# Routing gate worked inside the mixer's steps, in groups of two sequences, with the mixer's residual on VectorE

**Trace summary.** How to read it: one execution, slowest core, us unless ns; L and a number is a source line. 1 busy time by engine, 2 the same in 40 slices (tenths; PEclk the granted TensorE clock), 3 DMA queues, 4 the chain that set the end, 5 groups by cost and what they waited for, 6 DMA issues and landing times. The chain is left out here.

```text
span 1630.6 us, 31518 instructions
## 1 busy us (share of the span) xinstructions
PE 1099.8 (67%) x9300; PEld 718.8 (44%) x9301; DVE 965.9 (59%) x2372; ACT 788.8 (48%) x1732; POOL 909.9 (56%) x971
## 2 busy tenths in 40 slices
PE   1788888888768888578018066625220099999996
PEld 1333333343323333267008034425220078888885
DVE  2888887888768887467763288857213033333332
ACT  1477776777657777311304076644011045454552
POOL 1456555566436563343015367765777547677776
PEclk7899999999889999755559598865555599999998
DMA  4533333343224442264005311401223134444443
GB/s 104 159 92 87 96 87 88 96 107 96 77 58 106 92 99 77 82 213 146 5 27 129 63 33 33 131 7 52 75 74 109 60 41 66 60 66 62 67 65 38
DMA packets 101238, 131.37 MB, mean 81 GB/s; under 512 B 23442, under 2 KB 72658, under 8 KB 97410
## 3 DMA queue, kind: packets, MB, share of 16 engines
q0 software_dynamic: 40608, 44.17, 16.8%
q1 hardware_dynamic: 52466, 72.62, 14.3%
q10 hardware_dynamic: 8032, 12.93, 2.2%
HBM read 65.79 MB, written 63.33 MB: 79 GB/s over the span
## 5 line engine op out<-in xcount | busy, mean ns | idle before, releaser
L551 DVE TENSOR_REDUCE mx<-psS 128x2 f32<-128x768 f32 (+3 forms) x384 | 387.7, 1041 | 123.9 <-PE psS L442 118.0
L622 ACT ACTIVATE probs<-psE 128x512 f32<-128x512 f32 (+2 forms) x768 | 351.9, 524 | 129.4 <-PE psE L456 126.1
L344 POOL TENSOR_SCALAR_AFFINE_SELECT probs<-probs 128x512 f32<-128x512 f32 x256 | 161.1, 639 | 256.4 <-ACT probs L622 256.3
L2079 POOL DMA_INDIRECT out<-ex_y,ex_xg x144 | 223.7, 1554 | 110.6 <-DVE ex_y L2061 83.2
L456 PE MATMUL psE<-qop,kop 63*128 63x512 bf16 (+3 forms) x1024 | 188.4, 310 | 53.4 <-ACT probs L622 28.0
L468 PE MATMUL psY<-probs,vaug 128*32 128x512 f32 (+3 forms) x2048 | 171.3, 454 | 10.1 <-POOL probs L344 10.1
L1723 POOL DMA_INDIRECT expert_tab<-gt_table_rows,gt_idx x128 | 123.6, 966 | 43.4 <-issue 37.6
L442 PE MATMUL psS<-kop,qop 61*128 61x128 bf16 (+3 forms) x1024 | 142.9, 309 | 0.0
L2061 DVE TENSOR_SCALAR ex_y<-ex_psY,ex_wc 128x128 f32<-128x128 f32 x144 | 43.9, 346 | 152.7 <-DMA out<-ex_y,ex_xg 93.7
L437 PE MATMUL psS<-maskq,spread 64*128 64x128 bf16 (+2 forms) x1536 | 116.5, 226 | 15.3 <-DVE mx L551 15.2
L2010 PE MATMUL ex_psY<-ah_w3s,ex_h 128*128 (+1 forms) x864 | 110.7, 278 | 11.2 <-DVE ex_h L2067 11.1
(11 more groups left out here) (322 smaller groups left out, 2296.7 us busy)
## 6 DMA issues: line engine op xcount, KB each, us to landing
y_scr<-ysb SPq DMA_DIRECT2D x64, 256.0 KB, 2.7
qkv_scr<-parts SPq DMA_DIRECT2D x32, 384.0 KB, 2.6
ex_xg<-expert_tab SPq DMA_DIRECT2D x72, 137.0 KB, 2.1
qop<-qkv_scr POOLq DMA_DIRECT2D x30, 192.0 KB, 4.8
kop<-qkv_scr POOLq DMA_DIRECT2D x30, 192.0 KB, 6.4
pj_num<-y_scr SPq DMA_DIRECT2D x16, 256.0 KB
pj_rec<-rec_scr SPq DMA_DIRECT2D x16, 256.0 KB
x_scr<-x_all ACTq DMA_DIRECT2D x16, 256.0 KB, 3.4
```

What stands on the lines that cost most here:

```text
L344: pool.affine_select(diag, diag, [[0, HG], [1, P]], ALU.is_ge, 0.0, base=0, channel_multiplier=-1).then_inc(s_msk, 1)
L551: dve.tensor_reduce(out, src, AX, ALU.max).then_inc(s_su, 1)
L622: act.activation(probs[st % 2][j][:, 2 * p + h0:2 * p + h0 + nh, :].rearrange("p h q -> p (h q)"), ring_bank(st, k)[:, 0:nh * W[j]], ACT.E ...
L2079: pool.indirect_dma_start(out, bass.IndirectOffsetOnAxis(ap=at, axis=0), y[m][:, a], None, compute_op=ALU.add)\
```

**Old kernel.**

| | us |
|---|---|
| median of 3 runs | 1636.04 (1630.39 to 1641.84) |
| the profiled execution | 1633.06 |
| its span, first to last instruction | 1630.6 |

**Reference program.**

```python
# mixer; x here is a layer norm of the residual stream
u, v = split(x @ in_proj_w + in_proj_b);  v = silu(v)
v_local = depthwise_conv3(v)
h_t = a * h_{t-1} + ssm_b * v_t;  y_t = ssm_c * h_t + ssm_d * v_t
out = (u * silu(y)) @ out_proj_w + out_proj_b
x = x_stream + layernorm(out + x) * ln_w + ln_b
# experts; x again a layer norm of the stream
y = rmsnorm(x, rms_w);  logits = y @ gate_w.T
vals, idx = top_k(logits, 2);  w = softmax(vals)
comb = sum over the two experts of w * (silu(y @ W1.T) * (y @ W2.T)) @ W3.T
x = x_stream + x + comb
```

**Modification.**

`gate` as a function is gone. Its instructions stand in `mixer`, in the steps of the engines' loops, which are written out now (24 steps instead of 18). The gate's groups are of two sequences (8 tiles), eight of them. `group(s, lag)` gives the group that an engine handles in step s. Group g has its variances taken and powered in step 2g+4, its table rows made and first turn and logits in step 2g+5, its routing in 2g+6, and its 16 scatters in 2g+7 and 2g+8, eight in each. The table rows are made by ScalarE (before: VectorE), the weights by Tanh (before: Exp and reciprocal). `yT` is one buffer instead of two, the turned rows share the mixer's `psX`, and the gate's small PSUM tiles share one bank. The three 512-wide residual operations are VectorE's, one step later. SP issues ten small loads ahead of the third x load and the five large ones after the sixth.

```diff
-NG = 4
+NG = 8
+        def group(s, lag):
+            g = (s - lag) // 2
+            return g if (s - lag) % 2 == 0 and 0 <= g < NG else None
 # POOL, step s
             factors(s, ...)
-                if live(b, nb):
-                    pool.tensor_tensor(t2[:], x_all[:, bass.ds(TT * b, TT), :], rows_s[:, 2], ALU.add)
-                    pool.tensor_tensor(t1[:], hn[n][:], rows_s[:, 1], ALU.mult).then_inc(s_t1, 1)
...
-                    pool.tensor_tensor(x_all[:, bass.ds(TT * b, TT), :], t1[:], t2[:], ALU.add).then_inc(s_x3, 1)
+                for g, lo in ((group(s, 7), 0), (group(s, 8), GT)):
+                    if g is not None:
+                        scatter(g, lo, lo + GT)
+                if (g := group(s, 4)) is not None:
+                    pool.wait_ge(s_var, g + 1)
+                    pool.tensor_tensor(rr[:, g], vv[:, g], ghalf[:], ALU.pow).then_inc(s_gp, 1)
 # TensorE, step s: projection of s-2, residual of s-1 into PSUM, then
+                if (g := group(s, 6)) is not None:
+                    logits(2 * g + 1)
                 turn, products of s, then
+                if (g := group(s, 5)) is not None:
+                    turn_y(2 * g)
+                    logits(2 * g)
+                    turn_y(2 * g + 1)
+                if (g := group(s, 6)) is not None:
+                    slots(g)
 # ScalarE, step s
                 xn of s
+                if (g := group(s, 6)) is not None:
+                    copy_y(2 * g + 1)
                 xT, dv, vs, c0
+                if (g := group(s, 6)) is not None:
+                    act.wait_ge(s_d, g + 1)
+                    act.activation(th[:], d[:], ACT.Tanh, scale=0.5).then_inc(s_ex, 1)
                 silu of y, hn of s-2
+                if (g := group(s, 5)) is not None:
+                    act.wait_ge(s_acc, 3 * g + 3)
+                    for c in range(2):
+                        for t in range(GT * g + TT * c, GT * g + TT * c + TT):
+                            i = act.activation(trow[:, t, 0:C], x_all[:, t], ACT.Identity, bias=ybias[:, t:t + 1], ...)
+                        i.then_inc(s_y, 1)
+                    copy_y(2 * g)
+                if (g := group(s, 6)) is not None:
+                    for t in range(GT * g, GT * g + GT):
+                        i = act.activation(x_all[:, t], x_all[:, t], ACT.Identity, bias=acc_b[:, t:t + 1], ...)
+                    i.then_inc(s_base, 1)
 # VectorE, step s
+                r = s - 3
+                if live(r, nb):
+                    dve.wait_ge(s_hn, r + 1)
+                    dve.tensor_tensor(t1[:], hn[1 - n][:], rows_s[:, 1], ALU.mult).then_inc(s_t1, 1)
+                    dve.tensor_tensor(t2[:], x_all[:, TT * r:TT * r + TT, :], rows_s[:, 2], ALU.add).then_inc(s_t2, 1)
                 tap(0)
+                if live(r, nb):
...
+                    dve.tensor_tensor(x_all[:, TT * r:TT * r + TT, :], t1[:], t2[:], ALU.add).then_inc(s_x3, 1)
                 statistics of the projection, tap(2), chain
+                    for t in range(TT * r, TT * r + TT):
+                        i = dve.bn_stats(gstats[:, t], x_all[:, t])
+                if (g := group(s, 6)) is not None:
+                    route_first(g)
                 scan
+                if (g := group(s, 5)) is not None:
+                    row_factors(g)
+                if g is None and (g := group(s, 6)) is not None:
+                    route_second(g)
                 recurrence, statistics of s+2, z
+                if (g := group(s, 6)) is not None:
+                    route_weights(g)
+                    route_slots(g)
+                if (g := group(s, 4)) is not None:
+                    measure(g)
```

More of the change, by code:

```diff
@@ new lines, in mixer @@
+        gsem = lambda name: ctx.enter_context(nc.semaphore("gt_" + name))
+        gws, rmsw, iotae, w12, tri, gones, iota, slotb, ids, pad, turns = (ahead[n] for n in (
+            "gate_w", "rms_w", "iotae", "w12", "tri", "ones", "iota", "slotb", "ids", "pad", "turns"))
+        trow = gb("table_rows", [P, nt, YP])
+        zeros = gb("zeros", [P, C])
+        gstats = gb("stats", [P, nt, 6])
+        ga, gvb, gmean, gminus, gvar, acc_a, acc_b, ybias = (gb(n, [P, nt]) for n in (
+            "a", "b", "mean", "minus_mean", "var", "acc_a", "acc_b", "ybias"))
@@ new lines, in mixer @@
+        part = gb("part", [P, E])
+        idx = gb("idx", [P, NG, 2, GT], I32)
+        cnt, cnt2, tiles, last, onesf = (gb(n, [P, E]) for n in ("cnt", "cnt2", "tiles", "last", "onesf"))
+        padrow = gb("padrow", [P, E], I32)
+        full = gb("full", [P, E, NPAIR])
+        cmp, full2 = gb("cmp", [P, NPAIR, E]), gb("full2", [P, NPAIR, E])
+        ef, rel, e7, firsts, empty, rowf, limf = (gb(n, [P, NPAIR]) for n in ("ef", "rel", "e7", "firsts", "empty", "rowf", "limf"))
+        psM = ctx.enter_context(nc.psum_tensor("gt_psM", [P, 4, GT, E], F32))
@@ new lines, in mixer @@
+        psL, psS, psN = [psM[:, 0], psM[:, 1]], psM[:, 2], psM[:, 3, 0]
+        s_c2, s_var, s_gp, s_y, s_gtr, s_yT, s_lr, s_d, s_ex, s_mask, s_slot, s_idx, s_acc, s_base, s_scaled, s_rd, \
+            s_pad, s_out = (gsem(n) for n in (
+                "chain", "variances", "powers", "y_ready", "turned", "yT_ready", "logits_ready", "difference", "tanh_ready",
+                "masks", "slots", "index_ready", "factors", "base_ready", "matrices_scaled", "logits_read",
+                "pad_rows", "output_written"))
@@ L1361, in mixer @@
+        s_tab = [gsem(f"table_written{n}") for n in range(FLIGHT)]
+        LAST = 2 * NG + 7
         CHAIN = 7
@@ L1459, in step @@
                     pe.matmul(psU[n][:], win_s[:, 0:C], xT[n][:], start=True, stop=True).then_inc(s_uv, 1)
[L1460 removed]
+                if (g := group(s, 5)) is not None:
[4 more added lines that the diff above has]
+                    slots(g)
+            for s in range(LAST + 1):
+                step(s, s % 2)
+            pe.wait_ge(s_mask, 2 * NG)
+            pe.wait_ge(s_idx, NG)
+            pe.matmul(psN, gones[:], msum[:, NG - 1], start=True, stop=True).then_inc(s_slot, 1)
         @block.scalar
@@ new lines, in step @@
+                if (g := group(s, 6)) is not None:
[3 more added lines that the diff above has]
+                    measure(g)
+            for s in range(LAST + 1):
+                if s == 4:
+                    dve.wait_ge(s_ahead, 16 * SMALL)
+                    dve.tensor_scalar(gws[:], gws[:], rmsw[:, 0:1], None, ALU.mult).then_inc(s_scaled, 1)
+                step(s, s % 2)
+            dve.wait_ge(s_slot, NG + 1)
@@ L2128, in two_blocks_kernel @@
             ahead, loads = ahead_loads(nc, ctx, nb, gwT, rmsw, W1T, W2T, W3T, cst)
-            mixer(nc, x_all, x_scr, ident, win, wout, prm, rows, loads, nb)
             emap, rowb, lim = (sb(ctx, n, [P, w * NPAIR], I32) for n, w in (("emap", 1), ("rowb", 1), ("lim", 1)))
-            gate(nc, x_all, ident, ahead, emap, rowb, lim, expert_tab, out, nb)
+            mixer(nc, x_all, x_scr, ident, win, wout, prm, rows, ahead, loads, emap, rowb, lim, expert_tab, out, nb)
             experts(nc, ident, ahead, emap, rowb, lim, expert_tab, out, nb)
```

479 lines of the change are left out of this document (207 added, 272 removed).

**After the run.** The kernel now needs 3.5% less time.

The changed kernel took 1578.49 us (median; 1573.45 to 1583.63), the kernel before 1635.76 beside it: a ratio of 0.965, with a 95% interval of 0.960 to 0.970. The forecast was 1575. Its profiled execution took 1573.45 us, with a span of 1571.7.

A forecast was written before the change was run, and what follows sets the result against it. The gate was taken as 161 us of POOL issue behind the mixer. With 32 us pairs, then 63.6 us of POOL alone, the experts' first load came 58 us earlier: 1633.06 us to 1575, range 1554 to 1610.

The forecast's parts named there:

- The sum: Whole timeline: factors of steps 5 to 17, then POOL's remaining issues, experts' first load at 1240.3, 58 us earlier.
- Pairs: One odd and the next even mixer step, one gate group passing through: 32 us forecast, 30 to 34 likely.
- The mechanism: Chains meeting in the mixer: VectorE waits 4 to 5 us for the projection behind the second turn, POOL idles 3.
- odd-to-even half: Mixer pair, from POOL's factors in the odd step to those in the even step: 15.7 us.
- even-to-odd half: Mixer pair, from POOL's factors in the even step to those in the next odd step: 16.5 us.
- Fe: End of POOL's factors in an even mixer step, forecast 15.7 us after the odd step's.
- Fo: End of POOL's factors in an odd mixer step; the projection was forecast to end 10.3 us later.
- VectorE's pair: VectorE's work in a pair of mixer steps: two steps of 9.9 us plus 7.2 for the gate, 27 us.
- Rival 1: Mixer steps: POOL alone sets the pair at 28.8 us, with fewer waits; time 1556 us; chance 0.14.
- Rival 2: POOL's issues grow beside VectorE's wide work: pairs of 35 to 39 us, 1590 to 1612 (0.14), or 1623 (0.06).
- Rival 3: Mixer steps: POOL's and VectorE's queues take turns, their times add to 56 us a pair, 1707 us; chance 0.07.
- Tanh: ScalarE among the mixer's silus: possible table loads, 0 to 1.3 us per pair, taken as 0 with 8 us in range.

The follow-up runs named there:

- e5: Kernel of e3 with all 128 scatter issues behind the last step, as in e4: 1672.0 us (one run).
- e6: Kernel of e3 with each group's scatter issues split 4, 8 and 4 over three steps in place of 8 and 8: 1577.28 us, ratio 0.965.
- e3: Changed kernel with TensorE's projection ahead of the gate's two turns and first logits in each even step: 1559.96 us, ratio 0.954.
- e4: Changed kernel with all 128 scatter issues behind the last step, none in the steps: 1691.14 us (one run).
- e1: Kernel before the change with only the residual's three wide operations moved from POOL to VectorE, gate left behind the mixer: 1639.87 us, ratio 1.003.
- e2: Changed kernel with the residual's three operations back on POOL behind each step's factors, gate still in the steps: 1620.84 us, ratio 0.991.

**Why the prediction was right, and where it missed.**

**The sum.** Factors of steps 5, 7, 15 and 17 were forecast to end at 983, 1015, 1143 and 1172.5, the last issue at 1236, the first load at 1240.3; measured 980.8, 1012.2, 1139.6, 1169.6, 1235.1 and 1239.3. Pairs were 31.05 to 32.9 us where 32 was forecast. Of the 2.2 to 3.4 us by which the steps came early, 2.0 stand at the start already. I do not explain them: among the later experiments, which do the same work ahead of step 2, the first factors end anywhere between 925.96 (e5) and 935.85 (e6).

**The mechanism** held in the odd half. VectorE waits 5.6 us for a projection behind the second turn (4 to 5 forecast), and POOL 1.1 to 2.9 us for VectorE's chain (3 forecast). e3 shows it from the other side: with the projection first, the wait and 12.8 us of the steps are gone.

**The halves missed.** An odd-to-even half was forecast at 15.7 us and took 15.5 in the first pair with issues and 14.3 in the next three; an even-to-odd half 16.5, and took 17.4 in three of five. The failed step is in the even-to-odd half: "its chain ends at Fe + 14; POOL is through issues and power at Fe + 13". In the pair above, Fe is 1091.13. VectorE's chain ends at Fe + 13.8, but POOL is through only at Fe + 14.6 and goes on to the factors without a wait:

```profile
1102.79 2.94 POOL L1515 TENSOR_TENSOR gt_roots<-gt_variances,gt_mhalf 128x16 f32<-128x16 f32 x1
1104.76 0.17 DVE L1710 TENSOR_SCALAR mx_nrm_veps<-mx_nrm_var 128x8 f32<-128x8 f32 x1
1105.71 2.55 POOL L1479 TENSOR_TENSOR mx_nrm_rstd<-mx_nrm_veps,mx_mhalf 128x8 f32<-128x8 f32 x1
```

The term that was too small is the eight issues, 11.6 us in place of 10.1: the first, beside the scan, takes 1.79, two others 1.17 and 1.23, and 0.5 us of issue stands ahead of the first. The group's power is 3.05 in the mean, for 2.9. The odd-to-even half came out shorter by other terms: the projection ends at Fo + 9.7 (the forecast's 10.3 is more than its terms, which add up to 9.96), and the power away from VectorE's scan takes 1.64 to 1.67 us, where I took the 2.54 beside it for both. (POOL's pair was added up with 2.85 us for a pass of the factors, where its rows give 2.74.)

e4 says why the sum came out all the same: without issues the halves are 15.8 and 15.5 us, so the loop through ScalarE, TensorE and VectorE needs 31.3 us a pair by itself. POOL's delay of the one half comes off the other: in e4 ScalarE's norm starts 1.2 us behind the factors (1078.08 after 1076.83), held up by the silu ahead of it, in the changed kernel at once (1076.84 after 1076.81). That three pairs lie within 0.3 us of the forecast is partly luck, as the misses of the two halves cancel.

**VectorE's pair** was given 27 us of own work and has 24.1 of busy time. The residual's three operations were 2.05 us a step (2.0 forecast), but the stretch that went with them was 1.2 to 1.4 us a step (e1) and not 0.6. So the own work was 3 us less than forecast and the waits almost as much more, which is luck too.

**The rivals.** Rival 1 has its price nearly right (the pairs of e3 that POOL sets are 28.7 to 29.0) and its condition wrong: it would have needed another order on TensorE. Rival 2: the mean issue grew from 966 ns to 1034, by 8.8 us in all 128; beside a 512-wide operation of VectorE I read 1.22 us, beside the scan 1.79, and nothing longer. It makes POOL late in one half, but steps 5 to 17 take only 2.2 us more than without issues (e4). The Trainium skill names 3.1 us for a DMA held back by VectorE (SBUF — State Buffer, SBUF: two separate sides); here no issue takes more than 1.79, and from issue to landing it is 2.4 us in the median (2.3 before). Rival 3 did not come: VectorE finds the norm 0.9 us late (its wait at 1110.11 and 1078.38), not a half step.

**Tanh.** Its term was 0, and the trace has one table load in the whole mixer, 1.28 us, ahead of the first silu; Tanh runs among the silus without one. What the Trainium skill's figure of 2.66 us a switch (ScalarE: Activation LUTs, What ACT_TABLE_LOAD costs) would have added, an estimated 16 us, did not arise, as no switch did.

**The tail.** From step 17's factors to the end of the last issue it took 65.5 us for 63.6: three issues of 1.15 to 1.48 beside VectorE's plan, and gaps around the power. The 4.2 us from there to the first load stayed 4.2.

**What to carry to other kernels.**

Put work of another stage into a loop's steps only after asking, for each engine's queue, what will stand behind a foreign wait: the projection behind two turns cost 12.8 us of the gain, and a power behind too few issues 17. Busy time alone does not name the bound of a loop: POOL shows 24.6 of 31.7 us, is taken for 29.9 with its issue gaps, and yet its 80 issues cost 2.2 us in all. Take the suspected engine's work out (e4) before calling it the bound. An operation that looks free to move should be tried alone and left out alone: the residual costs 0.3% by itself and saves 2.6% together with the gate.

**What the hardware showed beyond that.**

- In the same loop TensorE was granted 0.69 to 0.73 of its clock in some pairs and 0.56 to 0.61 in others (e5), with 18 to 23 us busy of 27 to 30. An engine busy for less than four fifths of a loop still set its length, by 3.0 us a pair, because its logits, turn and residual stood in a chain that VectorE waits for.
- POOL's power takes 1.0 us on 4 columns, 1.64 on 8, 2.9 to 3.4 on 16 (3.33 beside VectorE's three wide operations, at 973.85) and 5.45 on 32 where VectorE does not scan; on 8 columns beside the scan 2.54. From 4 to 32 columns that is 4.45 us for 28 columns, 0.16 us each.
- A wide two-input operation on POOL and VectorE's two-input work stretch each other: VectorE's taps lost 0.2 us each and a 162 ns operation took 786 (e1 against before), and POOL's sum took 1.57 us where it takes 1.26 in e2.
